# One straight program for all batches, with the next batch's first query tile at the head of each joint attention

## The chip, the cores and the metric

One core of one Trainium2 chip runs the whole program. The metric is device time in microseconds, the median over several executions of the same kernel.

## The reference, cut to what matters

Four batches go one after another through three stages. First a patch embedding: 16-step windows, their Fourier transform and a linear map, 1024 tokens of width 64, to which 32 text tokens are appended (1056 in all). Then an attention over all tokens with a relative bias ("attention 1", or x), and after it a causal attention with 4 heads and a mixture of 8 experts, top 2 ("attention 2" and MoE, or y):

```python
h = _L0_tok_ref(x, W); h = concatenate([h, txt], axis=1)
h = h + attn(_layernorm(h), ...)   # softmax(q k^T + rel_bias) * scale @ v, proj, layernorm
h = h + ffn(_layernorm(h), ...)    # causal softmax attention, then
    # weights = top 2 of softmax(flat @ router_w.T)
    # out += weights[:, e] * ((silu(flat @ w1[e].T) * (flat @ w3[e].T)) @ w2[e].T)
```

## The kernel before, in words

The 1056 tokens are nine tiles: eight of 128 and one of 32 (`NT`, `FULL`, `REST`, `tokens`). Work is cut into named steps: `S1`/`S2` are scores of a query tile in 2 or 3 column groups (a group is one bank of 512 columns), `T1`/`T2` turn the tile's row maxima, `E1`/`E2` compute the transposed scores of key tiles on TensorE (PE) and their exponentials on ScalarE (ACT), `V1`/`V2` multiply them with the values, `O1`/`O2` divide by the sum on VectorE (DVE), `X2` turns the output of attention 2; `up` and `down` are the MoE. DVE takes the row maxima from the score banks (L1250, L1259), and a small operation joins the groups (L1265, L1279); GpSimd (POOL) then writes the maximum in two parts (L1006, L1007), and only then can `T1` or `T2` run. Score banks are 0 and 1, exponent banks 2 and 3, the outputs 4 and 5, all other steps ("jobs") alternate between 6 and 7.

The order is written out by hand as lists of steps, and every engine walks the same list and takes its part of each step. `attention_order` (L166) makes the list of an attention: with both attentions ("joint", `A12`) the query tiles of attention 2 run in falling order (8, 7, ..., 0), and those of attention 1, which belong to the next batch, follow five steps later (`late` = `A1_LATE` = 5), so tile 0 of attention 1 stands beside tile 3 of attention 2. `spread` mixes scores of one tile among the exponents and values of those before. In step k of the list stand the scores of tile k, the exponents of tile k-1 and the values of tile k-2.

There are six passes (`run_pass`, L415): ORDER_FIRST (setup and embedding of batch 0), ORDER_START (attention 1 of batch 0 beside the embedding of batch 1), ORDER_FULL twice as the body of a loop over b (attention 2 and MoE of batch b, attention 1 of b+1, embedding of b+2), ORDER_LAST1 and ORDER_END. Each pass is a block of its own. It ends with a barrier of all engines, GpSimd clears all semaphores (L1442), and a second barrier follows (L1443); `Plan` (L217) numbers score groups, exponentials and jobs from zero in each pass, and the waits use these numbers. The x loads stand at the head of SyncE's part of a pass (`load_x`, L366 and L437), the text load waits for `h1` (L439), and the outputs leave in a first part of six tiles and a rest (L461 to L464). The end of ORDER_FULL and ORDER_LAST1 is the MoE's `down` pieces (L738) with `gate_tile` on DVE (L1397, L1400, L1403).

Of the kernel before, what the change touches and what calls it, by code (L numbers as in the profile page):

```python
# [22 lines left out]
ALU = mybir.AluOpType  # L23
# [142 lines left out]
def attention_order(one, two, late=0):  # L166
# [3 lines left out]
    def tile1(k):  # L170
        return k - late if one and 0 <= k - late < NT else None
# [11 lines left out]
    for k in range(NT + 2 + late):  # L183
# [26 lines left out]
ORDER_FIRST = [[("fold", 0)]] + TOK_X + place(TOK_HEAD + TOK_TAIL, (WEIGHTS, WEIGHTS_AT))  # L210
ORDER_START = A1 + place(X_END + HEADS, (TOK_X + TOK_HEAD + TOK_TAIL, START_AT))
ORDER_FULL = A12_TOK + place(MOE + MOE_END, (X_END + HEADS, X_AT), (TOK_HEAD + TOK_TAIL, NEXT_AT))
ORDER_LAST1 = A12_END + place(MOE + MOE_END, (X_END + HEADS, X_AT))
ORDER_END = A2 + Y_MID + MOE + MOE_END

class Plan:  # L217
# [5 lines left out]
    def __init__(self, order):  # L223
        order = sum(order, [])
        self.order, self.names = order, {s[0] for s in order}
        self.first = {}
        self.score, self.exp, self.job, self.used, self.output = {}, {}, {}, {}, {}
        ns = nk = nv = 0
        for at, s in enumerate(order):
            kind, i = s[0], s[1]  # L230
            self.first.setdefault(kind, at)
            if kind in ("S1", "S2"):
                self.score[s] = ns
                ns += 1
            if kind in ("E1", "E2"):
                self.exp[s] = nk
                assert nk < PT_RING or nk - PT_RING in self.used, "the ring of exponentials is too short"
                nk += 1
            if kind in ("V1", "V2"):
                nv += 1  # L240
                for e in [("E1", i, s[2])] if kind == "V1" else [("E2", i, h, s[2]) for h in range(NH)]:
                    self.used[self.exp[e]] = nv
                self.output[kind, i] = nv
            if kind in self.JOBS:
                self.job[kind, i] = len(self.job)
            if kind in self.TURNS:
                for p in range(2):
                    self.job[kind, p] = len(self.job)
        self.scores, self.exps = ns, nk

    def before(self, a, b):

        return a in self.first and (b not in self.first or self.first[a] < self.first[b])

    def count(self, step, among):

        return 1 + sum(self.before(a, step) for a in among if a != step)
# [5 lines left out]
def program(nc, A, out):  # L263
    ctx = ExitStack()
    with ctx:
# [136 lines left out]
        s_masks = sem("s_masks")  # L402
# [7 lines left out]
        s_out = ctx.enter_context(nc.semaphore("s_out"))  # L410
# [4 lines left out]
        def run_pass(plan, by, b_tok):  # L415

            has_tok, has_y, has_end = "tok" in plan.names, "up" in plan.names, "ln2a" in plan.names
            is_first, is_last = "fold" in plan.names, "ln2a" not in plan.names

            def taken(eng, name, k):

                n = plan.job[name, k]
                eng.wait_ge(s_taken[n % 2], n // 2 + 1)

            def job_bank(name, k):
                return 6 + plan.job[name, k] % 2

            with nc.Block() as block:
                @block.sync  # L430
                def _(sp):
                    if is_first:
                        wv = A["tok_w"].rearrange("o (f c) -> f o c", c=C)
                        sp.dma_start(dft[:, :], A["dft"]).then_inc(s_w, 16)
                        sp.dma_start(w_raw[:, :, :], wv).then_inc(s_w, 16)
                    if has_tok:
                        load_x(sp, b_tok, s_xload)  # L437
                        if has_end:
                            sp.wait_ge(s_h1, 1)  # L439
                        if is_first:  # L440
                            sp.wait_ge(s_zero, 1)
                        sp.dma_start(h0[0:TXT, FULL, :], A["txt"][b_tok]).then_inc(s_txt, 16)
                    if is_first:
                        for off, name, n in ((G1, "ln1_g", C), (B1, "ln1_b", C), (BQKV, "qkv_b", 192), (BPROJ, "proj_b", C),
                                             (G2, "ln2_g", C), (B2, "ln2_b", C), (FW1, "f_ln1", C), (FW2, "f_ln2", C)):
                            sp.dma_start(par[:, off:off + n], A[name].to_broadcast([P, n])).then_inc(s_par, 16)
                        sp.dma_start(scale[:, :], A["attn_scale"].to_broadcast([P, 1])).then_inc(s_par, 16)

                        tab = A["bias_table"]
                        sp.dma_start(ext[:, 0:BIAS_PAD], tab[:, 0:BIAS_PAD]).then_inc(s_ext, 16)  # L450
                        sp.dma_start(ext[:, BIAS_PAD:BIAS_PAD + SPAN], tab).then_inc(s_ext, 16)
                        tail = BIAS_LEN - BIAS_PAD - SPAN
                        sp.dma_start(ext[:, BIAS_PAD + SPAN:].unsqueeze(2),
# [1058 lines left out]
```

## Time and profile before

| | us |
|---|---|
| median of 3 runs | 895.12 (893.87 to 895.28) |
| profiled execution, its own time | 894.03 |
| its span | 892.3 |
| busy: PE, DVE, ACT, POOL | 700.5, 520.9, 346.8, 138.0 |
| first instruction of PE in the passes after the first | 72.60, 181.31, 382.57, 580.04, 754.78 |

The span runs from the first to the last instruction of the profile; the execution's own time is 1.7 us more.
### The profile page before, as it was taken

4: the chain of work that ended last, by engine and by line, in shares of the span. 5: the costliest groups of instructions: out<-in, count | busy, mean ns of one | idle time of the engine just before them, and what ended most of it. 6: DMA issues, size and time to landing. Idle time of an engine off the chain costs nothing. (4 is left out here: it accounts for less than half of the span.)

```text
span 892.3 us, 17730 instructions
## 1 busy us (share of the span) xinstructions
PE 700.5 (79%) x7005; PEld 507.5 (57%) x7021; DVE 520.9 (58%) x1244; ACT 346.8 (39%) x798; POOL 138.0 (15%) x251
## 2 busy tenths in 40 slices
PE   6648984478999788678999788687998787875596
PEld 6335862335776567535776567535777476453276
DVE  0553434565544588665544588675544897753566
ACT  0233322535533435325533435335543451454331
POOL 4120015100102232000102132000112230001100
PEclk9956977569998879969999879969998998798799
DMA  9405000050000000050000000000000000000000
GB/s 171 88 0 97 1 1 1 1 97 1 3 2 1 1 1 2 13 99 1 2 2 1 1 0 2 13 1 1 3 1 2 1 1 13 1 2 1 1 1 13
DMA packets 23853, 14.41 MB, mean 16 GB/s; under 512 B 14426, under 2 KB 23642, under 8 KB 23770
## 3 DMA queue, kind: packets, MB, share of 16 engines
q1 hardware_dynamic: 16426, 10.86, 6.7%
q10 hardware_dynamic: 7344, 2.39, 1.7%
q8 instruction: 59, 0.97, 0.5%
q14 instruction: 24, 0.20, 0.1%
HBM read 12.16 MB, written 1.09 MB: 15 GB/s over the span
## 5 line engine op out<-in xcount | busy, mean ns | idle before, releaser
L1250 DVE TENSOR_REDUCE pmax<-bank 128x1 f32<-128x512 f32 (+14 forms) x288 | 152.1, 537 | 123.4 <-PE bank L648 57.4
L895 ACT ACTIVATE pt<-bank 128x512 f32<-128x512 f32 (+4 forms) x328 | 141.3, 462 | 107.4 <-PE bank L621 33.2
L720 PE MATMUL bank<-ht_m,wt_hi 128*128 128x384 bf16 (+3 forms) x264 | 90.5, 349 | 31.5 <-DVE hid L1410 31.1
L738 PE MATMUL bank<-w2s,hid 128*128 128x128 f32 (+4 forms) x792 | 106.5, 280 | 0.4 <-DVE hid L1410 0.4
L738 PEld LDWEIGHTS bank<-w2s,hid 128*128 128x128 f32 (+2 forms) x792 | 102.2, 191 | 5.9 <-DVE hid L1410 0.9
L645 PE MATMUL bank<-fk,fq 128*32 128x352 bf16 (+6 forms) x232 | 86.5, 378 | 22.4 <-PEq L1443 10.4
L927 ACT ACTIVATE silu<-bank 128x384 f32<-128x384 f32 (+2 forms) x132 | 59.5, 463 | 101.1 <-PE bank L721 100.0
L631 PE MATMUL bank<-v,pt 128*128 128x65 f32 (+3 forms) x648 | 87.6, 278 | 5.8 <-ACT pt L895 5.7
L721 PE MATMUL bank<-ht_m,wt_lo 128*128 128x384 bf16 (+3 forms) x264 | 89.8, 347 | 0.0
L631 PEld LDWEIGHTS bank<-v,pt 128*128 128x128 f32 (+3 forms) x648 | 77.4, 185 | 15.3 <-issue 5.0
L666 PE MATMUL bank<-fqm,fk 128*128 128x128 bf16 (+1 forms) x720 | 69.4, 213 | 21.0 <-ACT pt L895 19.0
L1410 DVE TENSOR_TENSOR hid<-bank,silu 128x384 f32<-128x384 f32 (+2 forms) x132 | 65.8, 519 | 33.6 <-ACT silu L927 32.9
L666 PEld LDWEIGHTS bank<-fqm,fk 128*128 128x128 bf16 x720 | 44.8, 99 | 55.6 <-issue 44.5
L615 PE MATMUL bank<-qt,kt 128*128 128x128 bf16 (+1 forms) x324 | 62.5, 224 | 5.9 <-ACT pt L895 4.1
L1259 DVE CUSTOM_DVE_ANT_0 bank<-bank,relq 128x384 f32<-128x384 f32 (+6 forms) x60 | 33.3, 556 | 57.8 <-PE bank L592 57.7
L616 PE MATMUL bank<-qm,kt 128*128 128x128 bf16 (+1 forms) x324 | 62.2, 223 | 0.0
L720 PEld LDWEIGHTS bank<-ht_m,wt_hi 128*128 128x128 bf16 (+1 forms) x264 | 29.3, 111 | 56.3 <-DVE hid L1410 43.8
L1006 POOL TENSOR_SCALAR fqb<-rmax 128x4 bf16<-128x4 f32 (+1 forms) x36 | 8.6, 239 | 318.9 <-DVE rmax L1279 318.9
L682 PE MATMUL bank<-pt,vf 128*32 128x128 f32 (+2 forms) x1440 | 46.4, 263 | 8.4 <-ACT pt L895 8.0
L645 PEld LDWEIGHTS bank<-fk,fq 128*128 128x128 bf16 (+1 forms) x240 | 24.9, 105 | 43.1 <-issue 24.3
L615 PEld LDWEIGHTS bank<-qt,kt 128*128 128x128 bf16 x324 | 32.7, 101 | 22.7 <-issue 11.8
L682 PEld LDWEIGHTS bank<-pt,vf 128*32 128x32 f32 (+1 forms) x1440 | 33.5, 112 | 15.4 <-issue 13.1
(225 smaller groups left out, 1248.4 us busy)
## 6 DMA issues: line engine op xcount, KB each, us to landing
xs<-in_x SPq DMA_DIRECT2D x8, 1024.0 KB, 10.9
hid<-in_w ACTq DMA_DIRECT2D x4, 320.0 KB
out_dram<-res SPq DMA_DIRECT2D x4, 192.0 KB, 2.3
pt<-bias_ext SPq DMA_DIRECT2D x1, 576.0 KB, 7.1
pt<-in_w ACTq DMA_DIRECT2D x1, 340.0 KB, 12.8
hid<-in_tok_w SPq DMA_DIRECT2D x1, 288.0 KB
out_dram<-res SPq DMA_DIRECT2D x4, 64.0 KB, 1.7
const<-in_const ACTq DMA_DIRECT2D x1, 212.5 KB, 2.6
```

The lines of the kernel that those rows point to most:

```text
L615: nc.tensor.matmul(o, kt1[:, P * j:P * j + kw], qt[:, q0:q0 + w], start=True, stop=False)
L616: last = nc.tensor.matmul(o, kt2[:, P * j:P * j + kw], qm[:, q0:q0 + w], start=False, stop=(j > i))
L631: last = nc.tensor.matmul(bank[5][0:w, 0:C + 1], pt[0:kw, g % PT_RING, w * jj:w * jj + w], v1[0:kw, j, :], start=(j == 0), stop=(j == NT - 1))
L645: last = nc.tensor.matmul(dst[0:w, 0:k1 - k0], fq[:, h // 2, q0:q0 + w], fk[:, h % 2, k0:k1], start=True, stop=not diag)
L666: last = nc.tensor.matmul(o, fk[:, h % 2, P * j:P * j + kw], fqm[:, h // 2, q0:q0 + w], start=True, stop=(j < i))
L682: last = nc.tensor.matmul(bank[4][32 * h:32 * h + 32, 0:w], vf[0:kw, j, h % 2, :], pt[0:kw, g % PT_RING, w * jj:w * jj + w], start=(j == 0 ...
L720: nc.tensor.matmul(dst, wt(wt_hi, first + c, r), ht_m[:, a:z], start=True, stop=False)
L721: last = nc.tensor.matmul(dst, wt(wt_lo, first + c, r), ht_m[:, a:z], start=False, stop=True)
L738: last = nc.tensor.matmul(dst[0:w, C * e0:C * (e0 + ne)], hid[0:r, t % 2, c, q0:q0 + w], w2s[0:r, C * blk:C * (blk + ne)], start=(c == 0), ...
L895: nc.scalar.activation(pt[0:kw, g % PT_RING, 0:m * w], bank[2 + g % 2][0:kw, 0:m * w], ACT.Exp, scale=scale_).then_inc(s_exp, 1)
L1250: nc.vector.tensor_reduce(parts[:, n:n + 1], bank[g % 2][0:w, 0:cols[1] - cols[0]], AX.X, ALU.max).then_inc(s_red, 1)
L1410: nc.vector.tensor_tensor(hid[0:r, t % 2, c, 0:z - a], bank[2 * pair(n) + 1][0:r, 0:z - a], silu[0:r, n % 3, 0:z - a], ALU.mult).then_inc( ...
```

## The change

The six passes become one list, `ORDER`, in which each step also carries its batch. `Plan` numbers everything through; all waits use the running numbers (so `s_h1, 1` becomes `s_h1, b + 1`). The loop is written out, so ORDER_FULL's steps stand twice. No barrier and no clearing of semaphores stays between passes; where the barrier had ordered things, waits are added: a score or exponent bank waits for the last `up` that read it, a value bank for the last `gate_tile` that read it, the first scores for the weights' copies (`s_lo`, `s_w2c`), and `S1` for the clearing of `qm` (`s_qm`). SyncE issues the x load of batch b+1 once the embedding of batch b is read. POOL's wait for the outputs of the batch before (`s_out`) uses a running number too, and SyncE waits for all outputs once, at the end.

In `attention_order` with `late`, tile 0 of attention 1 leaves its place beside tile 3 of attention 2: its three score groups come first, its `T1` and `E1` are spread over the twelve score groups of attention 2's first tile (the one of 32 tokens), and its `V1` and `O1` head the next step. This is in ORDER_FULL (twice) and ORDER_LAST1.

```diff
     def tile1(k):
-        return k - late if one and 0 <= k - late < NT else None
+        return k - late if one and (late > 0) <= k - late < NT else None
...
+        if late and k == 0:
+            out += parts("S1", 0, a1_s) + spread(scores, step("T1", 0) + parts("E1", 0, a1_k))
+            continue
+        if late and k == 1:
+            rest = parts("V1", 0, a1_k) + step("O1", 0) + rest
         out += spread(rest, scores) if scores and rest else rest + scores
...
-ORDER_FIRST = [[("fold", 0)]] + TOK_X + place(TOK_HEAD + TOK_TAIL, (WEIGHTS, WEIGHTS_AT))
-ORDER_START = A1 + place(X_END + HEADS, (TOK_X + TOK_HEAD + TOK_TAIL, START_AT))
-ORDER_FULL = A12_TOK + place(MOE + MOE_END, (X_END + HEADS, X_AT), (TOK_HEAD + TOK_TAIL, NEXT_AT))
-ORDER_LAST1 = A12_END + place(MOE + MOE_END, (X_END + HEADS, X_AT))
-ORDER_END = A2 + Y_MID + MOE + MOE_END
+SETUP = {"fold", "wa", "wt", "w2blocks", "rel", "relq", "w2"}
+SHIFT = {e[0]: n for n, steps in ((2, TOK_X + TOK_HEAD + TOK_TAIL), (1, A1 + X_END + HEADS)) for s in steps for e in s}
+
+def of_pass(b, steps):
+    return [[(e[0], 0 if e[0] in SETUP else b + SHIFT.get(e[0], 0)) + e[1:] for e in s] for s in steps]
+
+ORDER = of_pass(-2, [[("fold", 0)]] + TOK_X + place(TOK_HEAD + TOK_TAIL, (WEIGHTS, WEIGHTS_AT)))
+ORDER += of_pass(-1, A1 + place(X_END + HEADS, (TOK_X + TOK_HEAD + TOK_TAIL, START_AT)))
+for _b in range(B - 2):
+    ORDER += of_pass(_b, A12_TOK + place(MOE + MOE_END, (X_END + HEADS, X_AT), (TOK_HEAD + TOK_TAIL, NEXT_AT)))
+ORDER += of_pass(B - 2, A12_END + place(MOE + MOE_END, (X_END + HEADS, X_AT)))
+ORDER += of_pass(B - 1, A2 + Y_MID + MOE + MOE_END)
...
+                self.after_up[s], up_in[ns % 2] = up_in[ns % 2], 0
...
+                self.after_up[s], up_in[2 + nk % 2] = up_in[2 + nk % 2], 0
...
+                k = 5 if kind == "V1" else 4
+                self.after_down[s], down_in[k] = down_in[k], 0
...
+                def tok(b, g):
+
+                    if g == 2 and b + 1 < B:
+                        taken(sp, "tok", b, 2)
+                        load_x(sp, b + 1, s_xload)
...
                 def score_bank(*s):
+                    g = plan.score[s]
                     if g >= 2:
                         pe.wait_ge(s_red, g - 1)
+                    if plan.after_up[s]:
+                        pe.wait_ge(s_u, plan.after_up[s])
                     return bank[g % 2]
...
+                    if b == i == n == 0:
+                        pe.wait_ge(s_lo, len(wt_banks))
+                        pe.wait_ge(s_w2c, len(w2_banks))
...
+                    if plan.after_down["V1", b, i, n]:
+                        pe.wait_ge(s_res, plan.after_down["V1", b, i, n])
...
-            nums = [s.num for s in sems]
-            nc.gpsimd.sem_clear(range(min(nums), max(nums) + 1))
-            nc.all_engine_barrier()
-
-        run_pass(Plan(ORDER_FIRST), None, 0)
-        run_pass(Plan(ORDER_START), None, 1)
-        with nc.Fori(0, B - 2) as b:
-            run_pass(Plan(ORDER_FULL), b, b + 2)
-        run_pass(Plan(ORDER_LAST1), B - 2, None)
-        run_pass(Plan(ORDER_END), B - 1, None)
+        nums = [s.num for s in sems]
+        nc.gpsimd.sem_clear(range(min(nums), max(nums) + 1))
+        nc.all_engine_barrier()
```

## Rows read from the trace of the kernel before

**Rows 1.** First lines of the page: span, busy time by engine, granted clock in 40 slices
```profile
span 892.3 us, 17730 instructions
...
PE 700.5 (79%) x7005; PEld 507.5 (57%) x7021; DVE 520.9 (58%) x1244; ACT 346.8 (39%) x798; POOL 138.0 (15%) x251
...
PEclk9956977569998879969999879969998998798799
```

**Rows 2.** The view of waits: engine, line, what it waited for; total us, times, longest
```profile
DVE pmax L1250 <- PE bank L645: 34.0, 28, 6.9
...
PE bank L666 <- ACT pt L895: 19.0, 51, 0.5
...
PE bank L645 <- issue: 8.4, 1, 8.4
```

**Rows 3.** Timeline at the first and second boundary; start us, us, engine, line
```profile
71.29 0.29 DVE L1175 COPY w2s<-bank 128x128 f32<-128x128 f32 x1 [1.63 <-PE bank L502]
...
72.60 0.27 PE L591 MATMUL bank<-kt,qt 128*128 128x128 bf16 x1 [1.34 <-PEq L1443]
...
179.08 1.09 ACT L856 COPY kt<-bank 66x640 bf16<-66x640 bf16 x2 [0.35 <-PE bank L557]
...
181.80 0.94 DVE L1250 TENSOR_REDUCE pmax<-bank 32x1 f32<-32x352 f32 x2 [6.62 <-PE bank L645]
```

**Rows 4.** Timeline of VectorE at the third, fourth and fifth boundary
```profile
375.92 0.21 DVE L1403 TENSOR_TENSOR res<-gsum,base 32x64 f32<-32x64 f32 x1
...
383.08 0.94 DVE L1250 TENSOR_REDUCE pmax<-bank 32x1 f32<-32x352 f32 x2 [6.94 <-PE bank L645]
...
580.54 0.94 DVE L1250 TENSOR_REDUCE pmax<-bank 32x1 f32<-32x352 f32 x2 [3.08 <-PE bank L645]
...
755.27 0.94 DVE L1250 TENSOR_REDUCE pmax<-bank 32x1 f32<-32x352 f32 x2 [2.55 <-PE bank L645]
```

**Rows 5.** Timeline, costs of one query tile; 398.77 stands in for its transposed scores
```profile
73.01 0.30 DVE L1259 CUSTOM_DVE_ANT_0 bank<-bank,relq 128x128 f32<-128x128 f32 x1 [1.43 <-PE bank L592]
...
75.23 0.16 DVE L1265 TENSOR_REDUCE rmax<-pmax 128x1 f32<-128x3 f32 x1
...
398.77 0.62 PE L666 MATMUL bank<-fqm,fk 128*128 128x128 bf16 x8
...
436.27 1.06 PE L631 MATMUL bank<-v,pt 128*128 128x65 f32 x8
...
440.51 0.35 DVE L1271 TENSOR_SCALAR qkv<-bank,rec,scale 128x64 f32<-128x64 f32 x1
```

**Rows 6.** Timeline, head of the second joint attention: VectorE, then POOL
```profile
384.29 5.53 DVE L1250 TENSOR_REDUCE pmax<-bank 32x1 f32<-32x352 f32 x10 [0.27 <-PE bank L648]
...
391.50 5.64 DVE L1250 TENSOR_REDUCE pmax<-bank 128x1 f32<-128x512 f32 x8 [1.49 <-remote]
...
397.42 0.25 POOL L1006 TENSOR_SCALAR fqb<-rmax 128x4 bf16<-128x4 f32 x1 [6.79 <-DVE rmax L1279]
```

**Rows 7.** Timeline of TensorE, middle of that attention: the turns that begin four successive steps
```profile
421.58 0.29 PE L656 MATMUL bank<-identb,fqb 128*128 128x128 bf16 x2
...
428.93 0.28 PE L656 MATMUL bank<-identb,fqb 128*128 128x128 bf16 x2
...
435.30 0.28 PE L656 MATMUL bank<-identb,fqb 128*128 128x128 bf16 x2
...
443.11 0.28 PE L656 MATMUL bank<-identb,fqb 128*128 128x128 bf16 x2
```

**Rows 8.** View of windows, 5 us each: busy us (and instructions) by engine, PEclk, DMA share
```profile
387.00:392.00 5.00, 3.06 (x18) 1.22 (x19) 3.14 (x7) 0.50 (x2) 0.45 (x2) 0.50 0.95 157
...
427.00:432.00 5.00, 4.43 (x77) 3.22 (x78) 3.21 (x8) 2.54 (x8) 0.70 (x4) 1.00 0.00 0
```

**Rows 9.** SyncE's timeline, and a window, where the second x load will move
```profile
29.63 0.34 SPq L458 DMA_DIRECT2D pt<-bias_ext  x1
...
36.00:40.00 4.00, 2.76 (x24) 2.20 (x23) 2.95 (x10) 2.56 (x12) 0.87 (x1) 1.00 0.02 7
```

More of the change, by code:

```diff
@@ L223, in __init__ @@
     def __init__(self, order):
-        order = sum(order, [])
-        self.order, self.names = order, {s[0] for s in order}
+        self.order = order = sum(order, [])
         self.first = {}
         self.score, self.exp, self.job, self.used, self.output = {}, {}, {}, {}, {}
-        ns = nk = nv = 0
+        self.scores, self.exps = {}, {}
+        self.after_up, self.after_down = {}, {}
+        ns = nk = nv = nu = nd = 0
+        up_in, down_in = [0] * 6, [0] * 6
         for at, s in enumerate(order):
-            kind, i = s[0], s[1]
-            self.first.setdefault(kind, at)
+            kind, b, i = s[0], s[1], s[2]
+            self.first.setdefault((kind, b), at)
+            self.scores.setdefault((kind, b), ns)
+            self.exps.setdefault((kind, b), nk)
             if kind in ("S1", "S2"):
                 self.score[s] = ns
+                self.after_up[s], up_in[ns % 2] = up_in[ns % 2], 0
                 ns += 1
@@ L240, in __init__ @@
                 nv += 1
-                for e in [("E1", i, s[2])] if kind == "V1" else [("E2", i, h, s[2]) for h in range(NH)]:
+                for e in [("E1", b, i, s[3])] if kind == "V1" else [("E2", b, i, h, s[3]) for h in range(NH)]:
                     self.used[self.exp[e]] = nv
-                self.output[kind, i] = nv
+                self.output[kind, b, i] = nv
+                k = 5 if kind == "V1" else 4
+                self.after_down[s], down_in[k] = down_in[k], 0
+            if kind == "up":
+                nu += 1
+                for k in range(2):
+                    up_in[2 * pair(i * NC + s[3]) + k] = nu
+            if kind == "down" and (i + 1) % NC == 0:
+                down_in[4 + (2 * CHUNK_TILES + i // NC) % 2] = NT * b + 2 * CHUNK_TILES + i // NC + 1
             if kind in self.JOBS:
-                self.job[kind, i] = len(self.job)
+                self.job[kind, b, i] = len(self.job)
             if kind in self.TURNS:
                 for p in range(2):
[L248 to L253, printed above, removed]
+                    self.job[kind, b, p] = len(self.job)
     def count(self, step, among):
-        return 1 + sum(self.before(a, step) for a in among if a != step)
+        return sum(k in among and at <= self.first[step] for (k, _), at in self.first.items())
 CENTER, NORM_X, GAIN_X, SPLIT_X, SPLIT_Y = ("ln1a", "ln2a", "ln3a"), ("ln1b", "ln2b", "ln3b"), ("ln1c", "ln3c"), ("ln1c", "aosplit1"), ("ystart", "aosplit2", "rmsb")
```

1673 lines of the change are left out of this document (838 added, 835 removed).

## The prediction

> **What bounds the kernel now.** I read the page first, then the waits, then the timelines around the six places where a pass ends, then the joint attentions by engine. TensorE (PE) is busy 79% of the 892.3 us span and VectorE (DVE) 58%; the clock line dips again and again [rows 1]. So no single engine is full, and what can be won lies in stretches where PE stands. In the waits, the score reductions of attention 2 waited for their matmul 28 times for 34.0 us in all, once for 6.9 us, and one such matmul waited 8.4 us for nothing that the profile shows [rows 2]. The timelines put both at one place, the end of the first turn of the loop. There and at each other end of a pass all engines meet, semaphores are cleared, and only then does the next pass begin.
>
> **Part 1, the barriers and the loop.** The change makes six passes into one program, so five inner boundaries go; the sixth, at the end, stays, as does the setup before the first. Per boundary I ask which engine could have begun the next pass, and when.
>
> First boundary: DVE's last copy ends at 71.29 + 0.29 = 71.58, the next scores start at 72.60 [rows 3]. The added wait (s_w2c) lets them start just behind that copy: 1.0 us. Second: the last stack copy of ScalarE (ACT) ends at 179.08 + 1.09 = 180.17, the first reduction starts at 181.80 [rows 3]. A first reduction starts 0.41 us after its matmul (72.60 [rows 3] to 73.01 [rows 5]), so it can stand at 180.6: 1.2 us. At the other three, PE is done first and DVE last, with the output of the last token tile: it ends at 375.92 + 0.21 = 376.13 at the third, and PE can have two score groups waiting by then. DVE stood idle 6.94, 3.08 and 2.55 us [rows 4]; I take all of it. Sum: 1.0 + 1.2 + 6.94 + 3.08 + 2.55 = 14.8 us.
>
> The third gap is 6.94 where the fourth, the same pass without a jump back behind it, is 3.08; so 3.9 us belong to the loop's return [rows 4]. The Trainium skill (Runtime: NRT & Kernel Launch, section Instruction fetch mechanics) says that a taken branch to code outside the fetched window stalls for a fetch, and that straight code streams with its block crossings mostly hidden; by its first half these 3.9 us go. By the other half its "mostly" leaves something open, since the program is one pass body longer; that is a rival below.
>
> The new waits. A score bank now waits for the MoE product that last read it (s_u), a value bank for the output tile that last read it (s_res); both lie before DVE's last tile in DVE's own order, so they cost nothing. If that order did not cover them, PE would stop with the whole attention queued behind it. SyncE: the x loads move from the heads of passes to behind the patch embedding before them. The second load so starts once the bias load is out at 29.63 and the first embedding is read, near 35 us; the 16 DMA engines are busy 2% from 36 to 40 us, so it finds them free [rows 9]. The weights' last bytes may meet it for a microsecond; bound 0 to 1.2 us, I take 0, as the load's own latency puts its bytes behind theirs. The later loads leave the heads of the attentions, where the DMA share was 0.95 [rows 8]; the heads with and without a load run the same two 0.94 us reductions first [rows 4], so I take no gain. The output writes keep their place, the text load still waits for h1, and POOL's wait for the output semaphore is for writes a pass old: nothing. The table load of ACT moves behind the first turn of attention 1's tile 0; the three groups of that tile are spread over twelve score groups, which cover it.
>
> **Part 2, tile 0 at the head of three joint attentions.** What moves: three score groups (six matmuls, three DVE reductions and a small one), a turn T1 with its copy on ACT, three groups of transposed scores (20 matmuls, three exponentials), nine value products, the output O1 (two DVE operations) and POOL's two operations.
>
> Costs. DVE: 73.01 to 75.23 + 0.16, 2.4 us; O1 about 0.5 us (its larger half is 0.35) [rows 5]. PE at full clock: eight matmuls of 128 columns take 0.62, of which 0.22 is the last one's own, so 0.057 us each; 20 make 1.1 us; the scores have 2112 columns, 16.5 times 128, 0.9 us; the value products of four key tiles take 1.06, nine 2.2 us overlapped [rows 5]. With T1 it is 4.3 us.
>
> At the head DVE sets the pace: twelve reductions at 0.55 us (ten take 5.53), then 1.49 us idle while POOL and PE turn the maxima, then eight that take 5.64; from the first reduction at 383.08 [rows 4] to POOL at 397.42 it is 14.3 us [rows 6]. After: 2.4 (tile 0) + 6.9 (twelve and the small one). Then PE has the value products in front of the next scores: they can start when the twelfth score group is out, some 1 us before its reduction ends; DVE waits about 1.0, reduces 0.7, waits 0.4 for the second group behind the next values, reduces 0.7, O1 0.5, six more 4.5, 0.3 to POOL. That is 17.4, so 3.1 us longer. The idle 1.49 is filled, but by waits for value products and their O1. Bounds: 1.4 (2.4 + 0.5 − 1.5, products hidden wholly) and 4.2 (PE at 1.2 GHz, where it stands in the head now [rows 8], adds about 1.1 for the values). I take 3.1, which the chain gives.
>
> In the middle the same work is missing. The steps between turns of attention 2 take 7.35, 6.37 and 7.81 us [rows 7]. The first holds the tile's scores; there PE waits for exponentials at up to 0.5 us each [rows 2], so of 0.9 us I count 0.2. The second loses T1 and the transposed scores, 1.2 us of PE with PE busy 4.43 of 5 us [rows 8]: 1.0. The third loses the values, 2.2 us; ACT's exponentials then show, so 1.8. Together 3.0. Bounds: 1.5 (half of it slack) and 4.5 (all of it, and a bit of DVE). Net per attention +0.1 us, bounds 1.4 − 4.5 = −3.1 and 4.2 − 1.5 = +2.7; three times, +0.3 (−9.3 to +8.1).
>
> **Sum.** −14.8 + 0.3 = −14.5 us. The profiled execution took 894.03 us (1.7 us around its span), so 879.5; the median of before, 895.12, is 1.1 above it, so I predict a median of 880.5. About 0.2% (1.8 us) is what a measurement of this kernel can tell from no change.
>
> **The rivals.** *The head hides its guest.* For it: in 387 to 392 PE is busy 3.06 of 5 us at half clock [rows 8]; the clock there is 0.50, the lower of its two levels (1.2 GHz), after an idle boundary; without one it may stay at 2.4 GHz, the values then slip under the reductions, and the middle gives back all. Net −2.3 each, −6.9: 873.6. Against: DVE's 2.4 + 0.5 us fit in no gap but the 1.49. The Trainium skill (TensorE: Matmul & The Clock Gate, section Loop structure matters more than you think) ties the clock to how continuously PE is fed, which speaks for this one.
>
> *The code still has to come in.* A stall like the loop's 3.9 us stays somewhere in the unrolled body, since it is new code either way: 880.5 + 3.9 = 884.4. Against: the fourth and fifth gaps (3.08, 2.55) show no such extra, and these too lead into new code [rows 4].
>
> *Slower.* The extra PE work at the head runs at half clock and, with no boundary to separate it, PE keeps waiting in short pieces for DVE, so that the clock stays low into the middle, where PE is busy 4.43 of 5 us [rows 8]. There 5 us become up to 9.4. Some 7 us of such stretch more in each attention cost 6.2 us, 18.5 in all: 880.5 + 18.5 = 899. It decides above 14.8 / 3 = 4.9 us net per attention. Against: now the clock is 0.50 in the head and back at 1.00 in the middle [rows 8], with less PE work in between than there will be.
>
> *Nothing happens.* The stops are not the barrier's but of what each pass starts with: PE after the third boundary waited "for issue", not for a semaphore [rows 2]. Then only the order changes: near 895.
>
> **How the numbers follow.** Forecast 0.55 (877 to 884); hidden guest 0.25; code 0.12; slower 0.04; nothing 0.04. Faster is the first three, 0.92; same 0.04; slower 0.04. The range leaves out slower, nothing, and a part of the hidden guest (about 0.1): from 873.5, the value of that rival, to 887, the code rival with 2.5 us of the head's upper bound.
>
> **What would show it.** No barrier or drain inside the span; DVE idle under 0.5 us behind the small output of each pass; 9 to 11 us from the first reduction of a joint attention to the small one of twelve; POOL's operation for attention 2's second tile 16 to 18.5 us after the first reduction, not 14.3; the second and third middle steps at about 5.4 and 6.0 us. A middle step unchanged, a granted clock of 0.50 more than 18 us into an attention, or a new gap of microseconds without a releaser would break it.

## The result, and the profile after

| | us |
|---|---|
| changed kernel, median of 20 runs | 891.74 (879.70 to 899.95) |
| kernel before, 20 runs beside them | 895.10 (892.33 to 896.47) |
| ratio, with its 95% interval | 0.9943 (0.9922 to 0.9964), some 5.1 us |
| profiled execution of the changed kernel | 898.83, span 897.0 |

The change makes the kernel faster, but by well under 1%: 3.4 us by the medians and 5.1 by the ratio, a fourth to a third of the 14.5 us forecast; 891.7 lies above the range of 873.5 to 887.0. The ratio compares only executions within 1.5% of the fastest of their kernel, which drops the changed kernel's six from 894.2 us up and none of the kernel before, so it flatters the change. The second thing to see is the spread: 20 us, where the kernel before has 4. An execution's time goes with its mean granted clock: 879.7 us at 0.891, 886.5 at 0.880, 891.8 at 0.872, 899.95 at 0.863. The one profiled, 898.83, is among the three longest, so its total says less than its stretches. A second profile of the same kernel, `e0_after`, is of an execution of 891.6 us (span 889.7), close to the median.

Lines of the page of the changed kernel, answering to [rows 1]:

```profile
span 897.0 us, 17656 instructions
...
PE 709.5 (79%) x7002; PEld 517.9 (58%) x7021; DVE 520.9 (58%) x1244; ACT 345.4 (39%) x797; POOL 137.8 (15%) x250
...
PEclk9955987558999889959999889959999799699699
```

DVE is busy for the same 520.9 us as before, so it does the same work. PE is busy 9 us longer with the same work (x7002 and x7005): the matmuls themselves run longer, as rows below show. From the view of waits of the changed kernel (engine, line, what it waited for; total us, times, longest), answering to [rows 2]:

```profile
DVE pmax L1292 <- PE bank L692: 76.2, 106, 2.2
...
DVE pmax L1292 <- PE bank L634: 22.9, 33, 2.4
...
PE bank L710 <- ACT pt L940: 21.8, 55, 0.6
```

No wait of 6.9 or 8.4 us is left. What is left of DVE's waits for score groups of attention 2 has no big member: 2.2 us at most, but 106 of them. Timeline of VectorE in the changed kernel at the first, second and third boundary (start, us, engine, line), answering to [rows 3, 4]:

```profile
71.79 0.29 DVE L1217 COPY w2s<-bank 128x128 f32<-128x128 f32 x1 [1.63 <-PE bank L533]
72.60 0.30 DVE L1301 CUSTOM_DVE_ANT_0 bank<-bank,relq 128x128 f32<-128x128 f32 x1 [0.51 <-PE bank L634]
...
182.20 0.30 DVE L1301 CUSTOM_DVE_ANT_0 bank<-bank,relq 128x128 f32<-128x128 f32 x1 [5.76 <-PE bank L634]
...
383.30 0.21 DVE L1445 TENSOR_TENSOR res<-gsum,base 32x64 f32<-32x64 f32 x1
383.44 0.28 DVE L1301 CUSTOM_DVE_ANT_0 bank<-bank,relq 128x128 f32<-128x128 f32 x1
```

At the second boundary DVE still idles 5.76 us (6.62 before); there PE's first scores wait for ScalarE's last copies of the keys, not for a barrier. At the third the next attention's first reduction follows the last output with no idle time, where 6.94 us stood; the fourth and fifth look the same. So the boundaries did what was forecast. What comes behind them didn't. Timeline of VectorE, then of POOL, in the changed kernel at the head of its second joint attention, answering to [rows 6]:

```profile
385.19 0.97 DVE L1292 TENSOR_REDUCE pmax<-bank 32x1 f32<-32x352 f32 x2
386.81 1.59 DVE L1292 TENSOR_REDUCE pmax<-bank 32x1 f32<-32x352 f32 x3 [0.65 <-PE bank L692]
389.61 1.59 DVE L1292 TENSOR_REDUCE pmax<-bank 32x1 f32<-32x352 f32 x3 [1.21 <-PE bank L692]
392.19 2.23 DVE L1292 TENSOR_REDUCE pmax<-bank 32x1 f32<-32x352 f32 x4 [0.99 <-PE bank L692]
394.46 0.15 DVE L1321 TENSOR_REDUCE rmax<-pmax 32x4 f32<-32x12 f32 x1
396.24 0.69 DVE L1292 TENSOR_REDUCE pmax<-bank 128x1 f32<-128x512 f32 x1 [1.63 <-remote]
398.38 0.69 DVE L1292 TENSOR_REDUCE pmax<-bank 128x1 f32<-128x512 f32 x1 [1.44 <-PE bank L692]
...
405.62 0.25 POOL L1051 TENSOR_SCALAR fqb<-rmax 128x4 bf16<-128x4 f32 x1 [10.38 <-DVE rmax L1321]
```

Read the brackets. DVE, forecast to set the pace, waits for PE three times within the twelve reductions (0.65, 1.21, 0.99) and again behind them (1.63, 1.44). From the start of the first reduction (383.44) to POOL's row (405.62), which is what "head" means from here on, it is 22.18 us, where before had 14.3 [rows 4, 6] and the forecast 17.4. The first joint attention has 22.73, the third 22.19. Matmuls of the same stretch, from the timeline of TensorE in the changed kernel:

```profile
387.78 0.29 PE L657 MATMUL bank<-qt,kt 128*128 128x128 bf16 x1
...
388.72 0.31 PE L658 MATMUL bank<-qm,kt 128*128 128x128 bf16 x1
...
393.81 1.97 PE L675 MATMUL bank<-v,pt 128*128 128x65 f32 x8
396.00 1.80 PE L675 MATMUL bank<-v,pt 128*128 128x65 f32 x8 [0.22 <-issue]
```

Eight value products, the work of four key tiles, take 1.97 us; [rows 5] have 1.06. Between two score groups ten matmuls of transposed scores stand from 387.78 to 388.72 + 0.31, 1.25 us. Windows of the changed kernel, 5 us each (busy us and instructions by engine, PEclk, DMA share, GB/s), answering to [rows 8]:

```profile
380.00:385.00 5.00, 2.77 (x21) 1.27 (x18) 3.22 (x7) 1.43 (x3) 0.00 (x0) 1.00 0.07 14
...
383.00:388.00 5.00, 3.23 (x12) 1.06 (x13) 3.98 (x12) 0.26 (x1) 0.41 (x2) 0.70 0.07 15
388.00:393.00 5.00, 4.60 (x26) 2.41 (x25) 2.66 (x6) 2.48 (x3) 0.00 (x0) 0.50 0.00 0
393.00:398.00 5.00, 4.78 (x22) 4.20 (x22) 2.01 (x5) 0.27 (x1) 0.45 (x2) 0.50 0.00 0
398.00:403.00 5.00, 4.70 (x41) 2.48 (x39) 3.32 (x7) 1.24 (x5) 0.00 (x0) 0.50 0.00 0
```

and the same of the kernel before, from the tenth microsecond of that attention on:

```profile
393.00:398.00 5.00, 4.91 (x114) 2.76 (x110) 4.39 (x8) 1.82 (x7) 0.47 (x2) 0.85 0.01 3
398.00:403.00 5.00, 4.42 (x46) 2.58 (x44) 3.81 (x9) 4.07 (x9) 0.00 (x0) 1.00 0.00 0
```

At a granted clock of 0.50 (1.2 GHz) PE is busy 4.6 to 4.8 of 5 us, and DVE waits for it: PE has become the bound of the head. In the kernel before the clock was back at 1.00 when this attention was 15 us old; here it is still at 0.50 at 19 us. Note the first window too: the clock is at 1.00 when the attention begins and falls behind it, after 5 us in which PE was busy 2.77. So it is not the idle time of a barrier that lowers it here; there is none. The middle, from the timeline of TensorE in the changed kernel (the turns that answer to [rows 7]):

```profile
429.88 0.28 PE L700 MATMUL bank<-identb,fqb 128*128 128x128 bf16 x2
...
437.45 0.28 PE L700 MATMUL bank<-identb,fqb 128*128 128x128 bf16 x2
...
442.92 0.27 PE L700 MATMUL bank<-identb,fqb 128*128 128x128 bf16 x2
...
448.93 0.28 PE L700 MATMUL bank<-identb,fqb 128*128 128x128 bf16 x2
```

The steps are 7.57, 5.47 and 6.01 us where [rows 7] give 7.35, 6.37 and 7.81; the second and third were forecast at 5.4 and 6.0. By POOL's rows, which the accounts below use, the three steps go from 5.45 + 6.40 + 7.88 to 6.54 + 4.88 + 5.56, in all three joint attentions alike: 2.75 us less in sum, but the first step, which lost the tile's scores, grew by 1.1.

**Where the time went**, from the two profiles. From the start of the last output to the next first reduction, the third to fifth boundary are 12.8 us shorter. The stretch between attention 1's last turn and the first reduction of the next attention went from 63.4 to 60.9: −2.6. From the first reduction to the last of POOL's turns of attention 1, the three joint attentions went from 111.74, 111.78, 102.68 to 118.78, 116.61, 108.15: +17.3. Attention 1 of batch 0, whose order the change doesn't touch, took 3.4 us longer in this execution, with its clock at 0.50 until 88 us instead of 80; in `e0_after` it didn't (first reduction to last turn 45.7 us, 45.35 before), so that is not the change's. With −0.4 at the first boundary, +0.8 in the stretches from an attention's end to the last output and −1.0 in the last pass it is +4.7, as the spans have it (892.3 to 897.0). Of the 17.3, the heads make 23.5 (8.4, 7.8, 7.2), the middle steps give back 8.3, and the rest is mainly the step behind the head, 0.35 to 1.3 us longer each.

### The profile page after: what moved, and what is told of

It is laid out like the page before. It is cut to its first block, busy times and chain, and to the rows that moved or that the text cites. A ratio compares the mean times of both kernels' runs of the same rounds, so it can differ in the third digit from the quotient of the medians.

```text
span 897.0 us, 17656 instructions
## 1 busy us (share of the span) xinstructions
PE 709.5 (79%) x7002; PEld 517.9 (58%) x7021; DVE 520.9 (58%) x1244; ACT 345.4 (39%) x797; POOL 137.8 (15%) x250
## 4 chain that ended last, share of the span: by engine, by line
PE 57%; DVE 20%; ACT 14%; issue 6%; POOL 2%; DMA 1%; POOLq 0%; ACTq 0%; SPq 0%; DVEq 0%
PE bank L675 8%; ACT pt L940 7%; PE bank L783 7%; PE bank L728 5%; PE bank L710 4%; PE bank L689 4%; PE bank L546 4%; DVE hid L1452 4%; PE bank L657 3%; PE bank L765 3%; PE bank L766 2%; PE bank L658 2%; PE bank L663 2%; DVE gsum L1442 2%; PE bank L634 2%
## 5 line engine op out<-in xcount | busy, mean ns | idle before, releaser
L940 ACT ACTIVATE pt<-bank 128x512 f32<-128x512 f32 (+5 forms) x328 | 140.9, 462 | 113.9 <-PE bank L663 32.6
L765 PE MATMUL bank<-ht_m,wt_hi 128*128 128x384 bf16 (+3 forms) x264 | 88.2, 341 | 34.2 <-DVE hid L1452 33.6
L675 PE MATMUL bank<-v,pt 128*128 128x65 f32 (+3 forms) x648 | 94.5, 292 | 6.4 <-ACT pt L940 5.7
L675 PEld LDWEIGHTS bank<-v,pt 128*128 128x128 f32 (+3 forms) x648 | 84.7, 199 | 16.9 <-issue 6.4
L766 PE MATMUL bank<-ht_m,wt_lo 128*128 128x384 bf16 (+3 forms) x264 | 87.2, 338 | 0.0
L657 PE MATMUL bank<-qt,kt 128*128 128x128 bf16 (+1 forms) x324 | 65.5, 233 | 5.1 <-ACT pt L940 3.4
L658 PE MATMUL bank<-qm,kt 128*128 128x128 bf16 (+1 forms) x324 | 65.5, 233 | 0.0
L1051 POOL TENSOR_SCALAR qb<-rmax 128x1 bf16<-128x1 f32 (+1 forms) x36 | 7.8, 217 | 257.6 <-DVE rmax L1307 257.6
```

Of the source, the lines that this page charges most:

```text
L657: nc.tensor.matmul(o, kt1[:, P * j:P * j + kw], qt[:, q0:q0 + w], start=True, stop=False)
L658: last = nc.tensor.matmul(o, kt2[:, P * j:P * j + kw], qm[:, q0:q0 + w], start=False, stop=(j > i))
L675: last = nc.tensor.matmul(bank[5][0:w, 0:C + 1], pt[0:kw, g % PT_RING, w * jj:w * jj + w], v1[0:kw, j, :], start=(j == 0), stop=(j == NT - 1))
L765: nc.tensor.matmul(dst, wt(wt_hi, first + c, r), ht_m[:, a:z], start=True, stop=False)
L766: last = nc.tensor.matmul(dst, wt(wt_lo, first + c, r), ht_m[:, a:z], start=False, stop=True)
L940: nc.scalar.activation(pt[0:kw, g % PT_RING, 0:m * w], bank[2 + g % 2][0:kw, 0:m * w], ACT.Exp, scale=scale_).then_inc(s_exp, 1)
```

## The experiments

Medians, with the ratio to the kernel before on the same chip and its 95% interval. "Head" is as above, for the joint attentions 1, 2, 3 of the run's profile. The kernel before had a median of 894.08 us beside e0 to e3, 895.13 beside g1 to g4 and 894.50 beside h1 to h3; across these groups a run is compared by what it differs from its own kernel before.

| run | median us | ratio | heads |
|---|---|---|---|
| e1_oldorder | 880.09 (878.1 to 880.75) | 0.9846 (0.9833 to 0.9858) | old order |
| h3_oldorder | 880.51 (877.95 to 883.35) | 0.9854 (0.9835 to 0.9874) | old order |
| e3_unrolled | 889.76 (888.28 to 891.6) | 0.9949 (0.9936 to 0.9961) | old order |
| e2_tileonly | 904.32 (901.54 to 914.49) | 1.0119 (1.0093 to 1.0145) | 22.73, 22.73, 22.73 |
| e0_after | 891.52 (890.31 to 894.45) | 0.9969 (0.9957 to 0.9981) | 22.74, 22.19, 18.07 |
| g1_valueslate | 901.24 (899.38 to 901.55) | 1.0063 (1.0049 to 1.0077) | 24.12, 23.59, 23.58 |
| g2_scoresonly | 888.20 (887.06 to 888.6) | 0.9924 (0.9911 to 0.9937) | 16.93, 17.26, 17.26 |
| h1_expbehind | 891.78 (885.93 to 895.21) | 0.9960 (0.9940 to 0.9980) | 20.13, 20.32, 20.32 |
| g3_afterfill | 892.52 (886.71 to 894.09) | 0.9959 (0.9939 to 0.9979) | 21.84, 19.07, 19.08 |
| h2_fillone | 884.63 (882.82 to 889.06) | 0.9912 (0.9891 to 0.9933) | 22.73, 17.46, 17.46 |
| g4_oldorderfill | 886.34 (885.41 to 892.2) | 0.9918 (0.9896 to 0.9940) | old order |

**The two parts, each alone.** `e1_oldorder` is the one straight program with the old order of tile 0.

```diff
     def tile1(k):
-        return k - late if one and (late > 0) <= k - late < NT else None
+        return k - late if one and 0 <= k - late < NT else None
...
-        if late and k == 0:
-            out += parts("S1", 0, a1_s) + spread(scores, step("T1", 0) + parts("E1", 0, a1_k))
-            continue
-        if late and k == 1:
-            rest = parts("V1", 0, a1_k) + step("O1", 0) + rest
```

> One program without barriers, but tile 0 at its old place. Theory A (the five boundaries give what was worked out, and the time was lost in the heads of the joint attentions, where PE at its lower clock has to do the tile's 4.3 us of work, which takes 8 us there): 895.1 - 14.8 = 880, within 3 us, and 9 to 13 us below the changed kernel. Theory B (without the barriers the granted clock itself comes out lower, wherever tile 0 stands): 888 to 893, like the changed kernel, with a spread of over 10 us between executions.

Measured 880.09 beside 894.08: −14.0 us, and in a second run (`h3_oldorder`) 880.51. The first part gives what its 14.8 said. Timeline of VectorE in `e1_oldorder` at the third boundary:

```profile
371.75 0.21 DVE L1440 TENSOR_TENSOR res<-gsum,base 32x64 f32<-32x64 f32 x1
371.89 6.60 DVE L1287 TENSOR_REDUCE pmax<-bank 32x1 f32<-32x352 f32 x12
378.53 0.15 DVE L1316 TENSOR_REDUCE rmax<-pmax 32x4 f32<-32x12 f32 x1
380.17 2.25 DVE L1287 TENSOR_REDUCE pmax<-bank 128x1 f32<-128x512 f32 x3 [1.49 <-PE bank L684]
383.20 3.81 DVE L1287 TENSOR_REDUCE pmax<-bank 128x1 f32<-128x512 f32 x5 [0.77 <-PE bank L687]
```

Twelve reductions run without a break behind the last output: DVE sets the pace of this head, at 0.55 us each. The wait of 0.77 is new, and the head, from 371.89 to POOL's row at 387.29, is 15.4 us against 14.3; so 1.1 us of that gap comes back there. At the fourth and fifth boundary, whose heads took 15.0 us before, it is 0.4 and 0.2.

`e2_tileonly` is the reverse: barriers and loop of before, with the new order (the diff above, turned round, on the kernel before).

> The kernel before with its barriers and its loop, and only the new order of the joint attentions. Theory A: the trace of the changed kernel has +7.0 and +4.8 us from the first reduction to the last POOL row of the first two joint attentions, so 5 to 7 us three times: 910 to 916. Theory B: the order costs little, 893 to 898. The prediction's own number for this part was +0.3.

Measured +10.2 us by medians (904.32 beside 894.08), 1.0119 by the ratio. The second part alone makes the kernel slower, by 3.4 us per joint attention, where +0.1 was forecast. As a median 910 to 916 was too much for it (the profiled execution took 914.49), and 893 to 898 too little. Its heads are 22.73 in all three places, each behind a barrier. In this profile the clock is at 0.50 until 25 us into each of the three. So the long head is not caused by the missing barriers. And the two parts add: −14.0 + 10.2 = −3.8, where the whole change is −3.4 by the medians of the result and −2.6 by those of `e0_after`.

**The loop.** `e3_unrolled` writes the loop out and keeps the barriers.

```diff
-        with nc.Fori(0, B - 2) as b:
+        for b in range(B - 2):
             run_pass(Plan(ORDER_FULL), b, b + 2)
```

> The kernel before with its barriers, the loop written out. If the third boundary's extra 3.9 us belong to the jump back: 891.2, and DVE idle about 3.1 us at that boundary instead of 6.9. If new code costs a stall either way: 895.

Measured −4.3 us by medians, 3.9 expected. Timeline of VectorE in `e3_unrolled`, third boundary:

```profile
377.17 0.21 DVE L1403 TENSOR_TENSOR res<-gsum,base 32x64 f32<-32x64 f32 x1
379.95 0.94 DVE L1250 TENSOR_REDUCE pmax<-bank 32x1 f32<-32x352 f32 x2 [2.57 <-PE bank L645]
```

The idle time is 2.57 where [rows 4] have 6.94, the size of the other two: the difference, 4.4 us, was the jump back. (In this profile the attention behind it takes 113.0 us to attention 1's last turn, 111.8 before, so 1.2 of the 4.4 come back there.) The Trainium skill (Runtime: NRT & Kernel Launch, section Instruction fetch mechanics) says that a taken branch to code outside the fetched window stalls the engine for a fetch; this run agrees, with 4.4 us in the gap and 4.3 in the median, though it can't tell the fetch from whatever else the loop's return does. The 9.7 us from here to `e1_oldorder` are the five inner barriers with their clearing of semaphores, together with the moved x loads and the new waits, which no run takes apart.

**The changed kernel again, beside them.** `e0_after` is the changed kernel unedited.

> The changed kernel once more, for a second profile and its spread. Both theories: 880 to 900, median about 891; the time of an execution falls with its mean granted clock, by about 7 us for 0.01. In a fast one theory A expects the heads of the joint attentions (first reduction to POOL's operation for the tile of 32 tokens) at 9 to 10 us, where the profiled slow one took 11.8.

Median 891.52, beside 880.09 for the old order: the new order costs 11.4 us, 3.8 per attention. To POOL's row for the tile of 32 tokens it is 11.8, 11.3 and 10.8 us, not the 9 to 10 expected of a faster execution. Its profile holds a natural experiment. In the third head the clock rose in the middle, by itself. Timeline of VectorE, TensorE and POOL in `e0_after`, that head, which begins at 581.54:

```profile
592.77 0.69 DVE L1292 TENSOR_REDUCE pmax<-bank 128x1 f32<-128x512 f32 x1 [0.55 <-PE bank L689]
593.88 0.69 DVE L1292 TENSOR_REDUCE pmax<-bank 128x1 f32<-128x512 f32 x1 [0.42 <-PE bank L692]
...
591.41 1.10 PE L675 MATMUL bank<-v,pt 128*128 128x65 f32 x8
...
599.61 0.25 POOL L1051 TENSOR_SCALAR fqb<-rmax 128x4 bf16<-128x4 f32 x1 [6.77 <-DVE rmax L1321]
```

The values take 1.10 instead of 1.97, DVE's waits are 0.55 and 0.42 instead of 1.63 and 1.44, and the head is 18.07. The clock is at 0.50 there until 7.9 us into the attention; in the third head of the changed kernel's first profile it is so until 24.8 us, and that head took 22.19. The instructions and their order are the same, so the 4.1 us between the two are the clock's. The whole attention, to the last of POOL's turns, was 101.5 us against 108.2; before had 102.7.

**Which part of the guest costs it.** `g2_scoresonly` keeps only S1 of tile 0 at the head.

```diff
         if late and k == 0:
-            out += parts("S1", 0, a1_s) + spread(scores, step("T1", 0) + parts("E1", 0, a1_k))
+            out += parts("S1", 0, a1_s) + scores
             continue
-        if late and k == 1:
-            rest = parts("V1", 0, a1_k) + step("O1", 0) + rest
```

(Its other two lines let T1, E1, V1 and O1 stay at their old places, and S1 of tile 0 only once.)

> One program without barriers; only tile 0's three score groups stand at the head, its turn, exponents and values at their old places. Theory A: DVE pays its 2.4 us and little returns, so about 2.2 us three times above the version with the old order (880.1): 886 to 888, with POOL's row of the tile of 32 tokens at 9.4 to 9.7 us instead of 11.8, since no transposed scores stand between the score groups. If the scores alone were the whole loss it would be at 891.

Measured 888.2, 6.9 us under its kernel before, where `e1_oldorder` was 14.0 under its own: the scores alone cost 7.1 us, 2.4 per attention, which is what DVE's part of them was counted at. The changed kernel is 2.6 us under its own, so the rest of the guest adds 4.4, net of what the middle gives back. In its head the waits within the twelve are gone (ten reductions in 5.52 us).

`g1_valueslate` puts tile 0's V1 and O1 behind the exponentials of the 32-token tile instead of ahead of them.

```diff
         if late and k == 1:
-            rest = parts("V1", 0, a1_k) + step("O1", 0) + rest
+            rest = rest + parts("V1", 0, a1_k) + step("O1", 0)
```

> The changed kernel, but tile 0's values and O1 stand behind the exponents of attention 2's first tile instead of ahead of them. Theory A (at the lower clock four key tiles of values take 2.0 us of PE where 1.06 were counted, and DVE waits for scores behind them): the first reduction to POOL's row of the second tile shrinks from 22.7 or 22.0 to about 19.5 us, part of it is paid back in the next step; 2 us less per joint attention, 885 to 887. If not the place but the amount of work counts: 891 as the changed kernel.

A miss: 901.24, slower than before. The heads are 1.4 us longer than 22.7 and 22.2, not shorter. A value product that stands later is still issued before the head ends, and at 1.2 GHz PE has no slack there to hide it in; that reading is argued, no run isolates it. Its profile (span 899.5) is 9.8 us longer than that of `e0_after`, and the heads differ by 1.4, 1.4 and 5.5: the third so much because the clock rose early in `e0_after` and stays at 0.50 until 25 us here, as in the other two. By the outputs, 6.1 of the 9.8 us lie in that third attention and the MoE behind it, so most of the difference between the two profiles is an early rise that doesn't come. Its executions differ by only 2 us.

`h1_expbehind` moves T1 and E1 from between the twelve score groups to behind them.

```diff
         if late and k == 0:
-            out += parts("S1", 0, a1_s) + spread(scores, step("T1", 0) + parts("E1", 0, a1_k))
+            out += parts("S1", 0, a1_s) + scores
             continue
         if late and k == 1:
-            rest = parts("V1", 0, a1_k) + step("O1", 0) + rest
+            rest = step("T1", 0) + parts("E1", 0, a1_k) + parts("V1", 0, a1_k) + step("O1", 0) + rest
```

> The changed kernel, but tile 0's turn and transposed scores stand behind the twelve score groups of the tile of 32 tokens, ahead of its values. POOL's row for the tile of 32 tokens then comes at 9.3 or 8.5 us, as without them. If it is the sum of PE's work at 1.2 GHz that sets the end of the head (2.2 us transposed scores, 4.4 values, 4.3 scores, 2.8 exponents of attention 2 behind that point), the second tile's row stays at 22 to 23 us and the time at 889 to 893. If DVE's waits between the score groups were the loss, it comes 2 to 3 us earlier and the time falls to 883 to 886.

Measured 891.78, as the changed kernel: the time is what the sum of PE's work said, the heads are not, as they are 1.9 to 2.6 us shorter than the 22.7 and 22.2 at the low clock (20.1 to 20.3). Of the second head's 1.9 us, 0.7 is left at the end of that attention (115.9 us to POOL's last turn, 116.6 in the changed kernel's first profile), and nothing in the median. The clock is part of this: in that head it is at 1.00 from 390 to 396 us and at 0.50 again from 397 to 399. So this run doesn't separate an order's effect from the clock's.

**The clock by itself.** The rival cause is that the head's waits come from the order alone, whatever the clock. `g3_afterfill` keeps PE fed: behind each score group of the 32-token tile it issues two matmuls of 384 columns whose result nothing reads, in all four attentions 2, and six ahead of tile 0's last score group. `h2_fillone` has one instead of two, and only in the second and third joint attention; its edit is shown. Both do all of the changed kernel's work beside these.

```diff
+                    if i == 0 and n == 2 and b >= 2:
+                        pe.wait_ge(s_res, NT * (b - 1) - 1)
+                        keep(6)
                     dst = score_bank("S1", b, i, n)
...
                     last.then_inc(s_sc, 1)
+                    if PLACE[i] == 0 and 1 <= b < B - 1:
+                        keep(1)
+
+                def keep(n):
+                    for _ in range(n):
+                        nc.tensor.matmul(bank[5][:, P:512], identb[:, :], rel_hi[:, 0:384], start=True, stop=True,
+                                         skip_group_check=True)
```

> The changed kernel with matmuls added that nobody reads (two of 384 columns behind each score group of the tile of 32 tokens, six ahead of tile 0's last group), so that PE is not idle in the heads. If the clock is what made the head long (theory A), the second and third joint attention keep 2.4 GHz through the head, and POOL's row of the second tile stands at 17.5 to 18.5 us there, in spite of more PE work: 3 to 4 us less in each of the two, about 884. The first one enters at the lower clock and may lose some 3 us. If the amount of PE work is the cause whatever the clock, more of it makes it longer: above 895.

In `g3_afterfill` the clock held in the second and third head, and they are 19.07 and 19.08, 3.1 us shorter but above the 17.5 to 18.5 expected; the median, 892.52, missed 884. The matmuls without use cost PE time themselves: the first head still took 21.84, and the last attention 2, which has them but no guest, makes the pass 1.6 us longer than in `h2_fillone`. Its profile is of an execution of 888.94 us; why the median lies 3.6 above that is open.

> The changed kernel with fewer added matmuls: six ahead of tile 0's last group at the second and third joint attention, one behind each score group there, none at the first and last. If the clock holds at 2.4 GHz through these two heads, the second tile's row is at 17.5 to 18.5 us in both and the time 4 us each below the changed kernel's slow heads: 883 to 887. If one matmul is too little, the heads stay near 22 us and the time at 891 to 893.

`h2_fillone` is 884.63, 7 us under the changed kernel although PE has more to do. Windows of `h2_fillone`, second head:

```profile
383.00:388.00 5.00, 5.00 (x38) 2.62 (x37) 3.46 (x8) 2.72 (x4) 0.00 (x0) 1.00 0.00 0
388.00:393.00 5.00, 4.70 (x48) 3.58 (x47) 3.86 (x9) 0.83 (x5) 0.45 (x2) 1.00 0.02 3
393.00:398.00 5.00, 4.76 (x112) 2.94 (x113) 4.15 (x8) 2.01 (x8) 0.47 (x2) 1.00 0.00 0
```

and its timelines of VectorE, TensorE and POOL there:

```profile
388.51 0.15 DVE L1331 TENSOR_REDUCE rmax<-pmax 32x4 f32<-32x12 f32 x1
389.28 0.69 DVE L1302 TENSOR_REDUCE pmax<-bank 128x1 f32<-128x512 f32 x1 [0.62 <-PE bank L692]
390.39 0.69 DVE L1302 TENSOR_REDUCE pmax<-bank 128x1 f32<-128x512 f32 x1 [0.42 <-PE bank L695]
...
388.03 1.00 PE L678 MATMUL bank<-v,pt 128*128 128x65 f32 x8
...
396.13 0.25 POOL L1061 TENSOR_SCALAR fqb<-rmax 128x4 bf16<-128x4 f32 x1 [6.85 <-DVE rmax L1331]
```

Clock 1.00 throughout, with PE busy as much as in the changed kernel's head at 0.50; the values in 1.00 us, the head 17.46 from its first reduction at 378.67. The second and third attention take 112.15 and 102.27 us, beside 111.78 and 102.68 before: net +0.4 and −0.4. Between the last outputs of two passes it is 194.17 us in `h2_fillone`, 194.39 and 194.67 in the two runs of the old order, and 198.64 in the changed kernel's first profile. So with the clock held at 2.4 GHz the new order costs and gains next to nothing against the old order at the clock that it gets by itself (in `e1_oldorder` 0.50 until 14 and 18 us into these two). `h2_fillone` lies 4 us above the old order, each against its own kernel before; its first joint attention, unfilled, has the 22.73 and takes 117.3 us to attention 1's last turn against 111.5. The Trainium skill (TensorE: Matmul & The Clock Gate, section Loop structure matters more than you think) ties the clock to how continuously PE is fed; these two runs agree, as matmuls that do nothing else hold it at 1.00 where it was 0.50.

`g4_oldorderfill` puts two such matmuls behind each score group of the old order's head.

> The version with the old order and no barriers, with the same two added matmuls behind each score group of the head. There DVE sets the pace (7.0 us for the twelve reductions), so a higher clock can give only the last part of the head and the step behind it: 876 to 880 if it holds the clock; 882 to 886 if it does not and the added matmuls run at 1.2 GHz.

Windows of `g4_oldorderfill`, second head:

```profile
379.00:384.00 5.00, 4.18 (x20) 1.32 (x19) 3.22 (x7) 0.00 (x0) 0.34 (x2) 1.00 0.00 0
...
386.00:393.00 7.00, 6.05 (x112) 3.24 (x113) 4.49 (x9) 2.58 (x9) 0.47 (x2) 0.55 0.01 2
```

A miss: 886.34, 8.8 us under its kernel before where `e1_oldorder` was 14.0 under its own. The clock held only as long as the fillers came and fell to 0.50 behind them, 11.4 us into the attention. Within the twelve DVE sets the pace, so a faster PE gives nothing, and each reduction from the fourth on waits 0.17 us or more for a score group that now stands behind the fillers. Measured from the last output, the second head is 16.7 us against 15.3.

The fastest version is the old order in one program (`e1_oldorder`, `h3_oldorder`; the second was expected within 2 us of 880): 880 us, 1.5% under the kernel before and 1.3% under the changed one.

## Why the prediction was wrong

- **Five boundaries, −14.8: right in sum** (−14.0 measured alone). Term by term: the third to fifth lost all of their 6.94, 3.08 and 2.55 us of idle time, of which the next head took back 1.1, 0.4 and 0.2; at the first, DVE's idle time behind the copy fell by 0.9 (1.43 [rows 5] to 0.51), but the copy came later and the attention began only 0.4 us sooner; the second gave 2.6 where 1.2 was counted, but only 0.9 of it stands behind the last copy, which was what the term was about; the other 1.7 come from the stretch ahead of it, and why is open. So the sum is better than its terms.
- **The loop's return, 3.9: right** (4.3 in the median, 4.4 in the gap). The rival that the code's fetch stays somewhere falls: with the loop written out the gap is as small as the other two.
- **New waits and moved loads at nothing: not contradicted**, within what −14.0 against −14.8 leaves; no run has them alone.
- **The middle, −3.0: right in sum** (−2.75 by POOL's rows), and the second and third step are 5.47 and 6.01, forecast 5.4 and 6.0. The first was to shrink by 0.2 and grew, by 0.2 on PE's rows and 1.1 on POOL's; that POOL's other two steps shrank by 3.8 where 2.8 was counted made up for it, which is luck.
- **The head, +3.1 with an upper bound of +4.2: this step failed.** At the low clock it measured +7.2 to +8.4 (14.3, 14.3 and 15.0 us to 22.7, 22.2 and 22.2). The chain was added up with PE's rows of [rows 5], which stand at full clock, while [rows 8] had shown the head at 0.50; the prediction named that, but only as an upper bound, and too small. First, the clock's price on the values was put at 1.1 us, half of the 2.2 that they take at full clock; the eighteen matmuls take 1.97 + 1.80 + 0.69 instead of 1.00 + 1.00 + 0.43 (`h2_fillone`), 2.0 more, and DVE's two waits for them are 1.63 and 1.44 where 1.0 and 0.4 were counted. Second, the chain let the twelve reductions run through in 6.9 us, so that the turn and the transposed scores between them cost nothing; DVE waited 2.85 us there, 0.65 behind the turn (which itself waits for POOL) and 1.21 and 0.99 behind ten and eight transposed scores, where ten take 1.25 us. In `h2_fillone` the waits within the twelve come to 1.94, fillers and all, so this part is not the clock's alone. Third, what stands behind the guest is slower at 0.50 too: DVE's waits from the third reduction of 128 rows on are 1.5 us there and 0.2 in `h2_fillone`. These three are 0.9 + 2.0 + 1.3 of the 4.7 us between 17.46 and 22.18.
- **The chain's sum of 17.4 comes out at 2.4 GHz**: 17.46 twice, with fillers, and 18.07 where the clock rose within the head. Its terms don't quite: to the end of the small reduction behind the twelve it is 10.0 us in `h2_fillone` where 9.3 was counted, and the rest makes up for it. The wrong choice was which clock to count with, and that the bound moves from DVE to PE with it.
- **The net of +0.1 per attention** is +0.4 and −0.4 at the high clock (`h2_fillone` against the kernel before), +4.8 to +7.0 in the changed kernel's first profile, and +3.8 in medians.
- **The rivals.** "The head hides its guest" supposed a clock that stays up without a barrier; at the second and third joint attention it is up when the attention begins, but falls 0.8 to 1.6 us into it, in the old order (`e1_oldorder`) as in the new. "Slower" had the right mechanism, more PE work at a clock that stays low, but in the middle; it happened in the head. That the profiled 898.8 meets its 899 is luck: 3.4 us of it are attention 1 of batch 0. Its chance of 0.04 was too small: the trace had the clock at 0.50 in that place.

The spread fits this: in the two profiles the third joint attention takes 108.2 and 101.5 us, by when the clock rises, and attention 1 of batch 0 varies likewise by 3.0. That these make up the whole 20 us is not shown. What decides in which execution it rises early is open: the instructions are the same.

## What to carry to other kernels

Add up a moved piece at the clock of the place where it lands, not of the place where it was measured, and then ask again which engine is the bound there: at half the clock the values took twice as long, and PE took the lead from DVE. Where work is put into a gap of an engine, every other engine that shares the stretch needs slack for its part too; here the moved piece gave back 2.75 us in the middle and cost 7 to 8 at the head. When two changes come together, time each alone: one gave 14.0 us and the other took 10 to 11 back.

## What was not expected of the hardware

- At the lower clock a single record understates the price: a 128-column matmul shows 0.31 instead of 0.22 us, but they follow each other every 0.11 instead of 0.055 us, and eight value products take 1.97 instead of 1.00.
- With all inner barriers gone the clock still falls at the second and third joint attention: it is at 1.00 when they begin and at 0.50 two microseconds later, in the changed kernel and in the old order (`e1_oldorder`).
- Unread matmuls can shorten a kernel: one behind each of twelve score groups and six ahead took a head from 22.2 to 17.5 us and the median from 891.5 to 884.6; where DVE is the bound, two behind each group cost 5 us (14.0 under the kernel before to 8.8).
- Executions of identical instructions spread over 20 us (2.3%) in twenty of the changed kernel, 13 us in six of `e2_tileonly`; in the kernel before and the old order it was 3 to 6 us. But a long head alone doesn't do it: twelve of `e0_after` spread over 4 us and five of `g1_valueslate` over 2.
